# Cross attention in a decoder layer: alternating high and low key rows, fewer placing transfers, and a new order of stages

**Trace summary.** The page is one execution under the profiler, slowest core; times in us unless marked ns, Lnnn a source line. Parts: engine busy times, 40 slices in busy tenths (PEclk is TensorE's granted clock), DMA queues, the critical chain, the costliest instruction groups (busy, mean ns, idle before and its releaser), DMA issues.

```text
span 421.1 us, 7263 instructions; the slowest of 8 cores (415.5 to 421.1 us)
## 1 busy us (share of the span) xinstructions
PE 377.8 (90%) x2692; PEld 326.0 (77%) x2692; DVE 264.3 (63%) x513; ACT 221.0 (52%) x410; POOL 126.4 (30%) x160
## 2 busy tenths in 40 slices
PE   3567998986979898978999999999999999999995
PEld 1555777764757676746899898998998989989894
DVE  4745755568565746176756767568666686676734
ACT  3423536652434334552782855937659377394750
POOL 8933513464132000000034061160520614306430
PEclk9999999969775756695899999999999999999998
DMA  7866555413521100021313211223032230320001
GB/s 168 201 169 127 135 119 154 103 63 78 129 57 49 20 2 11 2 101 33 111 69 114 100 42 72 101 102 112 2 112 101 100 98 18 113 101 2 2 0 39
DMA packets 17979, 34.02 MB, mean 81 GB/s; under 512 B 8144, under 2 KB 12472, under 8 KB 15768
## 3 DMA queue, kind: packets, MB, share of 16 engines
q1 hardware_dynamic: 17432, 32.74, 27.6%
q0 software_dynamic: 512, 0.82, 0.8%
HBM read 23.63 MB, written 0.41 MB: 57 GB/s over the span
## 4 chain that ended last, share of the span: by engine, by line
PE 52%; DVE 1%; issue 0%
PE ex_p_e L1626 22%; PE ex_p_h L1611 21%; PE ex_p_c L1642 3%; PE ex_p_l L1574 2%; PE ex_p_x L1592 2%; PE ex_p_l L1592 2%; PE ex_p_l L1582 1%; PE ex_p_c L1562 0%; DVE ex_y L1737 0%; PE ex_p_c L1636 0%; DVE x_all L1744 0%; DVE ex_eo L1733 0%; DVE ex_inv L1742 0%
## 5 line engine op out<-in xcount | busy, mean ns | idle before, releaser
L1611 PE MATMUL ex_p_h<-ex_slots_hi,w_store 128*128 128x512 f32 x256 | 79.9, 394 | 0.0
L1626 PE MATMUL ex_p_e<-ex_w_hi,ex_h_hi 128*128 128x256 f32 x256 | 72.5, 283 | 0.0
L1626 PE MATMUL ex_p_e<-ex_w_hi,ex_h_lo 128*128 128x256 f32 x256 | 71.9, 281 | 0.0
L1626 PE MATMUL ex_p_e<-ex_w_lo,ex_h_hi 128*128 128x256 f32 x256 | 71.9, 281 | 0.0
L1709 DVE TENSOR_TENSOR ex_h_lo<-ex_h,ex_h_hi 128x512 fp32r<-128x512 f32 x64 | 43.3, 697 | 21.8 <-ACT ex_h_hi L1818 21.8
L1611 PEld LDWEIGHTS ex_p_h<-ex_slots_hi,w_store 128*128 128x128 f32 x256 | 47.8, 189 | 9.3
L1817 ACT ACTIVATE ex_h<-ex_p_h,b 128x512 f32<-128x512 f32 x64 | 44.2, 690 | 19.9 <-PE ex_p_h L1611 14.7
L1611 PE MATMUL ex_p_h<-ex_slots_lo,w_store 128*128 128x512 f32 x128 | 49.9, 390 | 0.0
L1626 PEld LDWEIGHTS ex_p_e<-ex_w_hi,ex_h_hi 128*128 128x128 f32 x256 | 48.3, 189 | 0.4
L1626 PEld LDWEIGHTS ex_p_e<-ex_w_hi,ex_h_lo 128*128 128x128 f32 x256 | 48.3, 189 | 0.3
L1626 PEld LDWEIGHTS ex_p_e<-ex_w_lo,ex_h_hi 128*128 128x128 f32 x256 | 48.4, 189 | 0.0
(11 more groups left out here) (281 smaller groups left out, 837.4 us busy)
## 6 DMA issues: line engine op xcount, KB each, us to landing
w_raw<-in_ffn_w_dram SPq DMA_DIRECT2D x16, 1024.0 KB, 5.0
qm_hi<-c_q_hi SPq DMA_DIRECT2D x32, 50.0 KB, 2.1
shared<-in_ctx_t_dram SPq DMA_DIRECT2D x4, 362.0 KB, 5.5
k_store<-c_k_hi SPq DMA_DIRECT2D x16, 90.5 KB, 2.1
b<-in_ffn_b_dram SPq DMA_DIRECT2D x8, 128.0 KB, 2.9
w_raw<-in_ffn_slots_dram SPq DMA_DIRECT2D x1, 1024.0 KB, 5.1
qm_hi<-s_q_hi SPq DMA_DIRECT2D x16, 50.0 KB, 3.0
qm_lo<-s_q_lo SPq DMA_DIRECT2D x16, 50.0 KB, 2.7
```

The costliest lines, as they stand in the source:

```text
L1611: mm = pe.matmul(p_h[m % 3][:, 0:R], w[:, c, cols], a[:, c, :], start=n == 0, stop=n == 3 * DC - 1)
L1626: mm = pe.matmul(p_e[b % 2][:, 0:D], a[:, m, rows], w[:, m, :], start=m == 0 and n == 0, stop=m == HC - 1 and n == 2)
```

**Timings so far.**

- time, median of 3 runs: 419.76 us (418.51 to 421.11)
- time of the profiled execution: 423.06 us
- its span, slowest core (3): 421.1 us, clock 0.911
- spans of the other cores: 415.5 to 417.4 us, clock 0.915 to 0.924
- PE busy: 377.8 us (90%)
- PEld busy: 326.0 us (77%)
- DVE, ACT, POOL busy: 264.3, 221.0, 126.4 us
- c_q_hi transfers: 32 issues, 2.1 us from issue to landing

**Computes.**

```python
def attn_self(x, Wq, Wk, Wv, Wo):            # causal, 16 heads of 16, rotary q and k
    q, k = rope(heads(x @ Wq.T)), rope(heads(x @ Wk.T))
    attn = softmax(where(causal, q @ k.T, -inf) / sqrt(16))
    return merge(attn @ heads(x @ Wv.T)) @ Wo.T

def attn_cross(x, ctx, Wq, bq, Wk, bk, Wv, bv, Wo, bo):   # 100 queries, 361 keys
    q, k, v = heads(x @ Wq + bq), heads(ctx @ Wk + bk), heads(ctx @ Wv + bv)
    return merge(softmax(q @ k.T * 16 ** -0.5) @ v) @ Wo + bo

def soft_moe(x):                             # 8 experts of 128 slots, hidden 1024
    xn, sn = rmsnorm(x, gamma), rmsnorm(slot_embeds, slot_gamma)
    logits = einsum('bnd,esd->bnes', xn, sn)
    dispatch, combine = softmax(logits, over n), softmax(logits, over e and s)
    slots = einsum('bnd,bnes->besd', xn, dispatch)
    eo = gelu(slots @ w1 + b1) @ w2 + b2
    return combine @ eo

x = x + attn_self(layernorm(x), ...)         # x: (32, 100, 256) float32
x = x + attn_cross(layernorm(x), ctx, ...)   # ctx: (32, 361, 256) float32
x = x + soft_moe(x)
```

**Modification.** The destination rows of high and low keys alternate (row 2r high, row 2r + 1 low). A transfer can then fill both from one source tile that holds high and low side by side; the matching query rows are the high query row twice, written by one transfer with a repeated source. An item has 4 high query transfers in place of 8 and 8 key transfers in place of 12. The pair rows count on a semaphore of their own, and the pairs of the last item are copied from those of item 1. The masks' semaphore is merged into that of the third item. The order of the pieces in `sa`, `xa` and `rt`, and some offsets, are changed on all engines.

```diff
--- before.py
+++ after.py
@@ -145,7 +145,7 @@
         KG = H * DK // P
         KH = 2 * DK
         SK = 3 * KH + H
-        PLACED = [16 * n for n in (16, 28, 40, 54)]
+        PLACED = [16 * n for n in (8, 16, 24, 32)]
         xw_hi = {n: sb(f"xw_{n}_hi", [P, DC, k], F32R)[:] for n, k in widths.items() if n != "k"}
         xw_lo = {n: sb(f"xw_{n}_lo", [P, DC, k], F32R)[:] for n, k in widths.items() if n != "k"}
         xw_hi["k"], xw_lo["k"] = part(w1_store, 0, D), part(w1_store, DC * D, D)
@@ -209,8 +209,8 @@
         oT_hi = sb("oT_hi", [P, DC, S], F32R)
         oT_lo = sb("oT_lo", [P, DC, S], F32R)
 
-        c_k_hi = sb("c_k_hi", [P, KG, SCP], F32R)
-        c_k_lo = sb("c_k_lo", [P, KG, SCP], F32R)
+        c_k = sb("c_k", [P, 2, KG, SCP], F32R)
+        c_k_hi, c_k_lo = c_k[:, 0], c_k[:, 1]
         k_store = sb("k_store", [P, 2, PAIRS * SCP], F32R)
         HALF = PAIRS // 2
         qm_flat = qm_lo[:].rearrange("p i t a s -> p (i t a s)")
@@ -256,7 +256,6 @@
         early_in = [sem(f"early_in{n}") for n in range(4)]
         late_in = sem("late_in")
         small_in = sem("small_in")
-        masks_in = sem("masks_in")
         biases_in = sem("biases_in")
         slots_in = sem("slots_in")
         filled = sem("filled")
@@ -325,10 +324,11 @@
         c_q_hi_placed = [sem("c_q_hi_placed0"), sem("c_q_hi_placed1")]
         c_q_lo_placed = [sem("c_q_lo_placed0"), sem("c_q_lo_placed1")]
         c_k_placed = sem("c_k_placed")
+        pairs_placed = sem("pairs_placed")
 
         def on_hi(b, n):
 
-            return (9 * (in_turn(b) - 1) + n) * 16
+            return (5 * (in_turn(b) - 1) + n) * 16
 
         c_s_made = sem("c_s_made")
         c_max_ready = sem("c_max_ready")
@@ -392,10 +392,10 @@
             return heads.unsqueeze(2).broadcast_to([S, H, 2, DK])
 
 
-        sa = places("v q max k back st0 o xn st1 mx0 qk st2 pv0 out mx1 pv2 pv1 st3 mx2 pv3 mx3")
+        sa = places("v q max k back st0 o st1 pv0 xn mx0 pv1 qk st2 out mx1 st3 pv2 mx2 pv3 mx3")
         cx = places("k0 k1 v0 v1 v2")
-        xa = places("pv11 mx0 max mx1 back mx2 xn mx3 o mx4 st0 mx5 st1 q mx6 st2 pv0 pv1 mx7 st3 mx8 st4 qT pv2 mx9 pv3 st5 out st6 mx10 pv5 pv4 mx11 st7 mx12 st8 pv6 pv7 slots mx13 st9 mx14 st10 pv8 st11 mx15 pv10 pv9")
-        rt = places("xn _ _ dispatch _ _ _ _ moments scale _")
+        xa = places("pv11 mx0 max mx1 back xn mx2 mx3 o mx4 st0 mx5 st1 mx6 q st2 pv0 pv1 mx7 st3 mx8 qT st4 pv2 mx9 mx10 pv3 st5 out st6 pv5 mx11 st7 pv4 st8 pv6 pv7 mx12 slots mx13 st9 mx14 st10 st11 pv8 mx15 pv9 pv10")
+        rt = places("xn _ dispatch _ _ _ _ moments _ scale _")
         STEPS = (-2, ROUTE + B + 1)
 
         AT_L = DC * S
@@ -452,7 +452,7 @@
             sp.dma_start(xw_v_raw, w["v"]).then_inc(early_in[3], 16)
             for dst, src in ((ident16, consts["ident_bf16"]), (mask, consts["causal"]), (maskT, consts["causal_t"]),
                              (shift_mask, consts["shift_mask"])):
-                sp.dma_start(dst[:], src).then_inc(masks_in, 16)
+                sp.dma_start(dst[:], src).then_inc(x_in[2], 16)
             for b in range(2, B):
                 sp.dma_start(x[:, b, :], x_dram[b]).then_inc(x_in[b], 16)
             sp.dma_start(w_o_raw, w["so"]).then_inc(late_in, 16)
@@ -498,10 +498,9 @@
                 else:
                     sp.wait_ge(c_sT_made, UNITS * (b + 2 - B))
                 sp.wait_ge(c_q_rounded, 2 * b + 2)
-                for kind in range(2):
-                    for m in range(P // KH):
-                        sp.dma_start(qp(b)[KH * kind:KH * kind + KH, 2 * m:2 * m + 2, :].bitcast(F32),
-                                     c_q_hi[KH * m:KH * m + KH].rearrange("p g i s -> p g (i s)").bitcast(F32)).then_inc(c_q_hi_placed[b % 2], 16)
+                for m in range(P // KH):
+                    sp.dma_start(qp(b)[0:2 * KH, 2 * m:2 * m + 2, :].bitcast(F32),
+                                 c_q_hi[KH * m:KH * m + KH].rearrange("p g i s -> p (g i s)").bitcast(F32).unsqueeze(1).broadcast_to([KH, 2, KG * 2 * S])).then_inc(c_q_hi_placed[b % 2], 16)
 
             def place_shift(b):
                 sp.wait_ge(c_shift_ready, b + 1)
@@ -511,17 +510,20 @@
                 sp.wait_ge(filled, PAIRS_FILLED)
                 if b == B - 1:
                     sp.wait_ge(s_sT_made, NT * B)
+                    sp.wait_ge(pairs_placed, 4 * 16)
                 for j in (0, HALF):
-                    sp.dma_start(kp(b, j, HALF)[3 * KH:SK].bitcast(F32), kp(0, j, HALF)[3 * KH:SK].bitcast(F32)).then_inc(c_k_placed, 16)
+                    sp.dma_start(kp(b, j, HALF)[3 * KH:SK].bitcast(F32), kp(1 if b == B - 1 else 0, j, HALF)[3 * KH:SK].bitcast(F32)).then_inc(pairs_placed, 16)
 
             def place_k(b):
                 sp.wait_ge(c_k_ready, KG * b + KG)
                 if b == B - 1:
                     sp.wait_ge(s_sT_made, NT * B)
-                for kind, t in enumerate((c_k_hi, c_k_lo, c_k_hi)):
-                    for m in range(P // KH):
-                        sp.dma_start(kp(b, 2 * m, 2)[KH * kind:KH * kind + KH].bitcast(F32),
-                                     t[KH * m:KH * m + KH].bitcast(F32)).then_inc(c_k_placed, 16)
+                for m in range(P // KH):
+                    sp.dma_start(kp(b, 2 * m, 2)[0:2 * KH].bitcast(F32),
+                                 c_k[KH * m:KH * m + KH].bitcast(F32)).then_inc(c_k_placed, 16)
+                for m in range(P // KH):
+                    sp.dma_start(kp(b, 2 * m, 2)[2 * KH:3 * KH].bitcast(F32),
+                                 c_k_hi[KH * m:KH * m + KH].bitcast(F32)).then_inc(c_k_placed, 16)
 
             def load_slots(b):
                 if b == 0:
@@ -610,7 +612,7 @@
                     pe.wait_ge(s_q_hi_placed[b % 2], HP * 16 * in_turn(b))
                     pe.wait_ge(s_k_ready, b + 1)
                 if t == 0 and b == 0:
-                    pe.wait_ge(masks_in, 16 * 4)
+                    pe.wait_ge(x_in[2], 5 * 16)
                 if t or b:
 
                     pe.wait_ge(s_max_ready, NT * b + t)
@@ -744,7 +746,7 @@
 
             def c_scores(b, h):
                 if h == 0:
-                    pe.wait_ge(c_q_hi_placed[b % 2], on_hi(b, 8))
+                    pe.wait_ge(c_q_hi_placed[b % 2], on_hi(b, 4))
                     pe.wait_ge(c_q_lo_placed[b % 2], 4 * 16 * in_turn(b))
                     if b == 0:
                         pe.wait_ge(filled, PAIRS_FILLED)
@@ -760,8 +762,10 @@
 
             def c_scores_t(b, u):
                 t, n = divmod(u, NK)
+                if u == 0 and b:
+                    pe.wait_ge(pairs_placed, (4 if b + 1 < B else 6) * 16)
                 if u == 0:
-                    pe.wait_ge(c_q_hi_placed[b % 2], on_hi(b, 9))
+                    pe.wait_ge(c_q_hi_placed[b % 2], on_hi(b, 5))
                 if u >= 2 or b:
                     pe.wait_ge(c_e_ready, UNITS * b + u - 1)
                 else:
@@ -861,7 +865,7 @@
 
             self_part = [(s_project_v, 0, sa["v"]), (s_transpose_q, 0, sa["q"]), (s_transpose_max, 1, sa["max"]),
                          (s_transpose_k, 0, sa["k"]), (s_transpose_back, 2, sa["back"]), (s_transpose_xn, -1, sa["xn"]),
-                         (s_transpose_o, 2, sa["o"]), (project_qk, -1, sa["qk"] - 0.091), (s_project_out, 2, sa["out"] - 0.052),
+                         (s_transpose_o, 2, sa["o"]), (project_qk, -1, sa["qk"] - 0.104), (s_project_out, 2, sa["out"] - 0.052),
                          (only(B - 3, bias_values), 2, sa["pv3"] + 0.001)]
             for t in range(NT):
                 self_part += [(of(s_scores, t), 0, sa[f"mx{t}"]), (of(s_scores_t, t), 1, sa[f"st{t}"]),
@@ -869,7 +873,7 @@
             context_part = [(of(project_k, t), 0, cx[f"k{t}"]) for t in range(KG)]
             context_part += [(of(project_v, j), 0, cx[f"v{j}"]) for j in range(NK)]
             cross_part = [(c_transpose_max, 1, xa["max"]), (transpose_slots, 1, xa["slots"]), (c_transpose_back, 2, xa["back"]),
-                          (c_transpose_o, 2, xa["o"]), (c_project_out, 2, xa["out"]), (c_transpose_xn, -1, xa["xn"]),
+                          (c_transpose_o, 2, xa["o"]), (c_project_out, 2, xa["out"] - 0.013), (c_transpose_xn, -1, xa["xn"]),
                           (project_q, -1, xa["q"]), (c_transpose_q, -1, xa["qT"])]
             cross_part += [(of(c_scores, h), 0, xa[f"mx{h}"]) for h in range(H)]
             cross_part += [(of(c_scores_t, u), 1, xa[f"st{u}"]) for u in range(UNITS)]
@@ -898,7 +902,7 @@
 
 
             def s_moments(b):
-                dve.wait_ge(x_in[b], 2 * 16 if b == 1 else 16)
+                dve.wait_ge(x_in[b], (1, 2, 5, 1)[b] * 16)
                 moments(dve, x, stats, mv, var, b, s_normed)
 
             def s_leave_xnT(b):
@@ -1047,7 +1051,7 @@
             def c_make_shift(b):
                 dve.wait_ge(c_maxT_made, b + 1)
                 if b:
-                    dve.wait_ge(c_q_hi_placed[(b - 1) % 2], on_hi(b - 1, 9))
```

(20 more changed lines are left out.)

**After the run.** New time over old: 1.010, so slower.

| | before | after |
|---|---|---|
| time, median | 419.76 us | 424.75 us |
| ratio, with its 95% interval | | 1.010 (1.0054 to 1.0147) |
| profiled execution | 423.06 us | 421.7 us |
| its spans, by core | 415.5 to 421.1 us | 412.1 to 419.6 us |
| clock, by core | 0.911 to 0.924 | 0.908 to 0.947 |

A forecast was written before the change was run, and what follows sets the result against it. The prediction took PE's many short waits in the attention stages, the first 200 us, as what the change acts on: 3.7 + 1 = 4.7 us, less about 0.7, is 4 us, from 419.8 to 415.8 us, 80% range 410.5 to 421.0.

The forecast's parts named there:

- The waits for the query transfers go, 3.7 us: Attention stages: PE's weight-load idle in three cases, waiting for the last high query transfers, 3.7 us, should go nearly whole.
- The 0.7 us that was to turn into the next wait on the maxima: Attention stages: about 0.7 us of the 4.7 us saved was to become PE's next wait on the row maxima.
- The low rows land last instead, still in time: Low query rows from Pool's queue land near 118.4, now last, ahead of 119.5 where PE's idle 1.42 us begin.
- The new order is worth 1 us: Reordered stages: of PE's waits on shift rows (5.0 us) and row maxima (7.1 us), 1 us goes; some only changes place.
- What attention saves moves the end one for one: Expert stages behind attention are mostly a chain of PE work left alone, so attention's saving moves the end equally.
- The named way to the slower side: Reordered stages place scores ahead of unready data or lengthen PE's low-clock stretch; one more window, 5 us, gives about 424 us.

**Why the prediction was wrong.**

The prediction was 415.8 us, a gain of 4 us; the measured ratio was 1.010, a loss of 1.0%. The main cause is the new order of the stages. With the order alone changed and the old transfers kept, the kernel took 424.57 us, 1.0093 of the kernel before, which is the loss of the whole change.

- **"The waits for the query transfers go, 3.7 us": near in size, but only when the load behind them is held back, and in part by luck.** With the transfers alone changed, and the 1 MB weight load kept from starting before the low query rows had landed, the kernel took 0.9916 of the time before, 3.5 us less. The idle time before the weight loads of the cross scores fell by 2.6 us on average (it was 13.0 to 14.0 us by core and became 10.4 to 11.1 us). The 3.7 us were idle time of the weight loads on core 3; PE itself stood idle for these rows for 2.2 us there, and the 0.86 us before its first cross score stayed. The key transfers changed along, so no run shows that the 3.5 us are these waits alone. The 0.7 us that was to turn into the next wait on the maxima measured 0.4 us (7.1 to 7.5 us on core 3 of this kernel).
- **"The low rows land last instead, still in time": failed for the first item, and the sum had no term for it.** The prediction followed the sync queue to the end of its query transfers and not to what stood next in it. That was the 1 MB load, which now started at 78.0 us, where it had started at 83.3 us on the same core. The longest landing of the low rows went from 3.4 to 8.0 us, and PE stood idle for 1.5 to 4.1 us before its first cross score. With the load held back in the changed kernel the idle time was 0.86 us on every core and the ratio fell from 1.010 to 1.0023, about 3 us; in the old order the same hold was worth 1.6 us, which is within what the measurement leaves uncertain.
- **"The new order is worth 1 us": wrong in sign and the largest miss.** With the load held in both, the new order raised the ratio from 0.9916 (0.9884 to 0.9949) to 1.0023 (0.9987 to 1.0058), 4.5 us. The order of self attention alone gave 1.0146, that of cross attention and routing alone 1.0086. The prediction had read the waits that the order might shorten. With the order alone they did become shorter (on core 3 the maxima's from 7.1 to 6.2 us, and the shift rows' together with the part that the profile leaves unnamed from 6.2 to 5.9 us), and PE's idle time ahead of the experts fell: by core it was 37.6 to 40.1 us and became 35.0 to 38.3 us. It was no help, as PE took longer over the same matmuls: on the slowest core it was busy for 168.4 us ahead of the experts, where the slowest core before had 164.1 us. To price a new order by the waits that it shortens was the step that failed.
- **"What attention saves moves the end one for one": held on each core, but the time is that of the slowest of eight.** From PE's first expert matmul to the end it took 217.7 to 218.5 us before, 217.9 to 218.9 us with the whole change and 217.9 to 218.6 us with the order alone. But before, the cores' spans had a standard deviation of 1.3 us around 416.3 us. With the order alone it was 3.4 us, around 419.4 us, and the slowest averaged 422.5 us. The span of a core follows its mean granted clock, in the kernel with the order alone at 2.5 us for each 0.01. With the line fitted through the cores and read at the same clock of 0.924, the order alone costs 1.9 us (418.2 against 416.3 us); the rest of its 4.2 us on the slowest core (422.5 against 418.3 us) goes with the lower clock of some cores. That the low clock makes these cores late is seen in single matmuls: the same 96x362 score product took 419 ns on average on one core of the changed kernel, at a clock of 0.83, and 569 ns on another whose clock was 0.50 in that stretch.
- **The named way to the slower side was the right one in part.** It foresaw one more window at low clock, 5 us, and about 424 us. That sum holds only if nothing is gained elsewhere, as 415.8 and 5 us are 420.8 us. The window came true on some cores (0.50 from 100 to 120 us on core 3), while others gained: core 2 had 1.00 from 140 to 160 us.

The sum, from the kernel before: the transfers with the load held back -3.5 us, the order +4.5 us, the early load under this order +3.2 us, together +4.2 us, or 1.0%.

The Trainium skill, "TensorE: Matmul & The Clock Gate", section What's actually happening, has the clock at one of two levels, set by how busy TensorE has been. The windows at 0.50 and 1.00 agree with the two levels. How busy PE is by the profile doesn't tell which of them it has here: with the order alone one core was at 0.50 for 34.1 us with PE busy for 34.0 of them, and a core of the changed kernel was at 1.00 for 20 us with PE busy for 16.2.

What stays open: why this order lets the low-clock stretches differ from core to core where the old one gave five cores the same 30.7 us of lost clock, and why PE takes longer over the same matmuls ahead of the experts at equal clock, where the 1.9 us must lie. No kernel was tried in which the idle time of PE was filled so as to hold the clock, so the clock's share rests on the fit (which explains 73% of the variance of the order-only cores) and on the matmuls' durations.

**What to carry to other kernels.**

When fewer transfers free a queue, read on in it: the next large load starts earlier and can delay small transfers that another queue is still waiting for; one wait on their semaphore keeps it back. Where TensorE's clock comes and goes, change transfers and order separately, and compare the spans and clocks of all cores, since a change can improve the median core and still lose on the slowest. A sum of waits on one core doesn't price a reordering: compare PE's busy time up to a common point as well as its idle time. And where a wait vanishes from a list, see whether an unnamed row has grown by as much.

**What the runs showed of the hardware that was not expected.**

- Two cores with one program, in one execution whose two dies had medians of 416.2 and 416.6 us, ended 13.0 us apart (408.9 us at clock 0.955 and 421.9 us at 0.917).
- The granted clock stood at 0.50 for 34.1 us on one core while PE was busy for 34.0 of them (the new order alone).
- One 1 MB load, issued 1.2 us after the first of four 50 KB transfers of another queue, stretched the longest of their landings to 8.0 us; with the load held it was 3.5 us.
